# Two gated delta-rule layers on eight cores: gates made chunk by chunk, outputs summed over heads and finished an iteration late, table decoding and experts moved

## The chip, the cores and the metric

The kernel runs on the eight cores of one Trainium2 chip, as one program. Two cores share a batch of the input; each computes the layers for 512 positions and stores 256 of them. No core sends anything to another. The time is the device time of the slowest core in microseconds. Everything is float32.

## The reference

The input is x of 4 x 512 x 256. Two layers, each of an attention part and a feed-forward part that both read the same normalised x:

```python
xn = layernorm(x);  x = x + L0_attn(xn) + L0_ffn(xn)
xn = layernorm(x);  x = x + L1_attn(xn) + L1_ffn(xn)

# attention, 16 key heads and 32 value heads of 128, per value head:
q, k, v = silu(causal_conv4(xn @ W));  z = xn @ W_z
q, k = l2norm(q) / sqrt(128), l2norm(k)
beta = sigmoid(b);  g = -exp(A_log) * softplus(a + dt_bias)
for t:                                   # a state S of 128 x 128
    S = S * exp(g[t])
    u = (v[t] - k[t] @ S) * beta[t];  S = S + outer(k[t], u)
    o[t] = q[t] @ S
# layer 0: rmsnorm(o) * norm_weight * silu(z)
# layer 1: rmsnorm(o * silu(z)) * norm_w
out = (all heads) @ W_out

L0_ffn: mean over tokens -> softmax over 6 experts -> the best 2, gelu between W1 and W2
L1_ffn: weights w = lut[idx] from a table of 16 values;  (silu(x @ gate) * (x @ up)) @ down
```

## The kernel before

Each layer is a **prologue** (`prologue`) and a **loop** (`delta_attention`), in separate blocks with a barrier between them. A helper class `HeadProjections` serves both.

The prologue normalises and turns x, makes the decay gains, projects and convolves the keys of 16 heads (taps on ACT L713 and DVE L959, silu, products of keys with keys on PE L619), and inverts small triangular blocks of 32 x 32 on POOL (L1075, L1077). In layer 0 it then computes the six experts, all of them, weighted by 0 where not chosen (`hidden` L631, Gelu L792, `join_expert` L645), while ACT and DVE decode the second layer's table: `Decode` handles nine slices of 480 columns; for each ACT makes eight candidates (L140) and DVE merges them by the bits of the index (L149, L158), and SP stores the slice to DRAM. In layer 1 the prologue loads that table and runs the second feed-forward part. Last, the prologue projects and convolves the first four heads: five projections a head (q, two v, two gates z) in `project` (L239), taps on ACT (L248) and DVE (L265), silu (L271, L278). The gates go through DRAM (`store_gates` L222).

The loop has 16 iterations: 4 groups of 4 key heads (8 value heads) times 4 chunks of 128 tokens. A body, in PE's order: block products for the inverse (L1406 into `Z`, L1420 `dx`, turn of the keys L1358, turn of `W` L1430, L1436, turn of the queries L1367, L1449), products with the state (L1460, L1466), keys by queries (L1373), `y` (L1478), state update (L1486) and output (L1491), turn of the output (L1510), products with W_out (L1519), turn of the next values (L1387). Between these pieces PE projects one more head in each of the first 12 iterations (`fill`, L239), so that the next group's q, v and z are ready. A projection goes to one of two PSUM banks in turn, and may start when the one that was in the bank two before has been read: by the convolution on DVE, or by silu for a gate. The order within a head was z0, q, z1, v0, v1.

ACT, in order: copy of Z (L1584), silu of gate z0 (L278), scaling of the values by the key norm (L1567), first tap (L248), copy and four squares of the turned keys (L1553, L1541), copies of block results (L1589 to L1610), squares of the queries, copies of y (L1653) and of the output (L1658), squares of the output with a sum (L1669), scaling of the keys (L1579). DVE: updates of W (L1767), convolution (L265), norm columns and diagonals (L1706), scans of the decay (L1716), masks (L1724 to L1733), state (L1746), gate times output (L1755), denominators (L1809), and eight adds of scaled products to x (L1819), each with its own factor from POOL (a power to -0.5, L1873). x has four lanes, one for each head in a group, which are added up at the start of layer 1 (L995 to L998) and at the end (L1932 to L1935). The next iteration's first PE instruction waits for the adds of half the heads, the next but one (dx) for all.

In layer 1 only the last two chunks of a group give outputs, and the gate is applied before the norm (`gate_first`).

Engine names: PE TensorE, ACT ScalarE, DVE VectorE, POOL GpSimd, SP the engine that issues most DMAs. Each engine works through its instructions in program order, waits included.

## Time and profile before

| | |
|---|---|
| time, median of three runs (lowest, highest) | 1202.79 us (1202.55, 1256.41) |
| the profiled execution, its time | 1191.33 us |
| its span, slowest core | 1189.4 us |
| spans of the eight cores | 1172.6 to 1189.4 us |
| PE busy | 990.7 us (83%) |
| DVE busy | 893.8 us (75%) |
| ACT busy | 698.8 us (59%) |
| POOL busy | 457.1 us (38%) |
| DMA | 165.87 MB, mean 139 GB/s |

Prologue 0 runs to about 195 us, loop 0 from there to 657, prologue 1 to 799, loop 1 to the end. Busy shares are means over these stages; the views by stage and the timelines of one iteration tell more. Matmuls are pipelined, so that two durations in a row overlap a little: the distance from start to start is the cost of a piece. A float32 product shows as two records.

### The profile page before, as it was taken

What the parts mean: (1) busy time and instruction counts of PE and PEld (TensorE: products, weight loads), DVE (VectorE), ACT (ScalarE), POOL (GpSimd) and SP (SyncE); (2) the same over time, 40 slices, a digit from 0 to 9 for tenths busy, and PEclk for the clock granted to TensorE, in tenths of its full rate; (3) what the DMA queues carried; (4) which work ended last, traced back from release to release, by engine and by line L of the source; (5) the groups of instructions that cost most, each with busy time, mean ns of one, the idle gap of its engine ahead of it and who ended that gap; (6) DMA issues with size and microseconds to landing.
All of it is one profiled execution on the core that took longest, in us unless ns stands there. A gap on an engine that the chain in (4) does not pass through costs nothing. (4 is left out here: it accounts for less than half of the span.)

```text
span 1189.4 us, 20857 instructions; the slowest of 8 cores (1172.6 to 1189.4 us)
## 1 busy us (share of the span) xinstructions
PE 990.7 (83%) x6852; PEld 731.2 (61%) x6852; DVE 893.8 (75%) x1835; ACT 698.8 (59%) x2125; POOL 457.1 (38%) x625
## 2 busy tenths in 40 slices
PE   4867985899989998998888477965899799899786
PEld 3444632577667766776787344733676677577675
DVE  5778996788788877887754768575888887788663
ACT  2547973666576667666644244245766757765742
POOL 1157002366077517641121106416624933851020
PEclk9888987999999999999788788887999999999888
DMA  8585245644573446343420458456564465434530
GB/s 218 120 235 150 94 139 119 192 121 129 156 211 113 110 140 216 99 131 95 129 80 22 154 147 224 116 160 183 151 202 135 120 192 170 120 100 125 149 101 10
DMA packets 197275, 165.87 MB, mean 139 GB/s; under 512 B 101584, under 2 KB 168016, under 8 KB 195792
## 3 DMA queue, kind: packets, MB, share of 16 engines
q1 hardware_dynamic: 180272, 156.14, 46.0%
q10 hardware_dynamic: 16896, 8.39, 2.5%
q8 instruction: 56, 0.92, 0.3%
q14 instruction: 51, 0.42, 0.1%
HBM read 119.54 MB, written 44.92 MB: 138 GB/s over the span
## 5 line engine op out<-in xcount | busy, mean ns | idle before, releaser
L239 PE MATMUL pj_l<-xT,w_l 128*128 128x512 f32 (+2 forms) x480 | 211.9, 565 | 2.2 <-DVE q_all_l L265 2.2
L1873 POOL TENSOR_TENSOR fac_l<-den_l,powers 128x4 f32<-128x4 f32 x48 | 48.0, 1007 | 223.5 <-DVE den_l L1809 223.1
L239 PEld LDWEIGHTS pj_l<-xT,w_l 128*128 128x128 f32 x480 | 85.8, 199 | 52.8 <-issue 43.2
L1077 POOL TENSOR_TENSOR late_t_l<-late_t_l,late_step_l 128x30 f32<-128x30 f32 (+9 forms) x180 | 111.7, 621 | 14.1
L265 DVE SCALAR_TENSOR_TENSOR v_all_l<-pj_l,taps_l,v_all_l 128x511 f32<-128x511 f32 x144 | 106.7, 743 | 9.5 <-ACT v_all_l L248 6.1
L1865 POOL TENSOR_TENSOR qd_l<-q_all_l,row_runs_l 128x512 f32<-128x512 f32 x40 | 52.0, 1321 | 153.7 <-PE kk_l L1373 153.6
L1075 POOL TENSOR_TENSOR late_step_l<-late_k,late_t_l 128x30 f32<-128x30 f32 (+9 forms) x180 | 103.4, 575 | 13.0
L1767 DVE TENSOR_SCALAR W_l<-gb_l 32x128 f32<-32x128 f32 x128 | 36.8, 287 | 74.1 <-PE gb_l L1420 71.1
L1519 PE MATMUL gb_l<-wo_l,gT_l 128*128 128x256 f32 x384 | 89.6, 383 | 2.1 <-ACT Z_l L1669 2.1
L1653 ACT ACTIVATE y_l<-gb_l 128x512 f32<-128x512 f32 x64 | 37.6, 597 | 90.3 <-PE gb_l L1478 90.2
L608 PE MATMUL bk_l<-xT,wk_l 128*128 128x512 f32 x128 | 73.7, 709 | 19.2 <-DVE keys_l L959 19.2
L959 DVE SCALAR_TENSOR_TENSOR keys_l<-bk_l,key_taps_l,keys_l 128x511 f32<-128x511 f32 (+2 forms) x96 | 71.2, 747 | 22.0 <-ACT keys_l L713 19.6
L1819 DVE SCALAR_TENSOR_TENSOR x<-gb_l,fac_l,x 128x256 f32<-128x256 f32 x192 | 77.4, 476 | 7.8 <-POOL fac_l L1873 6.7
L1716 DVE TENSOR_TENSOR_SCAN decay_l<-row_gains_l,diag_b_l 128x512 f32<-128x512 f32 x64 | 82.0, 1320 | 0.1
L1519 PEld LDWEIGHTS gb_l<-wo_l,gT_l 128*128 128x128 f32 x384 | 69.8, 190 | 14.8 <-ACT Z_l L1669 6.8
L1478 PE MATMUL gb_l<-vn_l,X_l 128*128 128x128 f32 x512 | 66.4, 284 | 8.4 <-ACT X_l L1610 5.5
L1567 ACT ACTIVATE vn_l<-kk_l,ncol_l 128x128 f32<-128x128 f32 x256 | 69.8, 399 | 0.0
L1478 PEld LDWEIGHTS gb_l<-vn_l,X_l 128*128 128x128 f32 x512 | 62.4, 198 | 12.0 <-issue 8.1
L1852 POOL TENSOR_SCALAR late_t_l<-late_k 128x1024 f32<-128x1024 f32 x6 | 22.3, 3724 | 121.5 <-POOLq L88 121.5
L239 PE MATMUL bk_l<-xT,w_l 128*128 128x512 f32 (+2 forms) x160 | 63.3, 556 | 5.9 <-ACT z_out_l L278 3.5
L1783 DVE SCALAR_TENSOR_TENSOR vn_l<-gb_l,run,vn_l 128x128 f32<-128x128 f32 x192 | 52.3, 343 | 20.2 <-PE gb_l L1460 20.2
L1669 ACT ACTIVATE Z_l<-gb_l 128x128 f32<-128x128 f32 x192 | 50.1, 292 | 27.0 <-PE gb_l L1510 27.0
(206 smaller groups left out, 2365.3 us busy)
## 6 DMA issues: line engine op xcount, KB each, us to landing
w_l<-in_wx SPq DMA_DIRECT2D x32, 640.0 KB, 5.6
row_gains_l<-rows_dram SPq DMA_DIRECT2D x32, 512.0 KB, 6.3
row_runs_l<-rows_dram SPq DMA_DIRECT2D x32, 512.0 KB, 7.6
zT_l<-z_dram SPq DMA_DIRECT2D x24, 512.0 KB, 6.0
k_dram<-keys_l ACTq DMA_DIRECT2D x32, 256.0 KB, 3.0
kk_dram<-key_kkS_l SPq DMA_DIRECT2D x32, 256.0 KB, 3.1
z_dram<-z_out_l SPq DMA_DIRECT2D x32, 256.0 KB, 2.6
kT_l<-k_dram SPq DMA_DIRECT2D x32, 256.0 KB, 2.9
```

The source lines that it names most:

```text
L239: ins = self.nc.tensor.matmul(self.bank(a, t)[:, 0:HALO + SEQ - at], self.w[:, a % WEIGHT_RING, k, t, :], self.m.xT[:, k, at:], start=(k = ...
L265: self.nc.vector.scalar_tensor_tensor(out, src, self.taps[:, a, t, i:i + 1], out, ALU.mult, ALU.add).then_inc(self.tap if i else self.conv ...
L608: ins = nc.tensor.matmul(pk[:, h % 2, :], wk[:, G, b, k, :], xnT[:, k, :], start=(k == 0), stop=(k == KD - 1))
L959: nc.vector.scalar_tensor_tensor(out, pk[:, h % 2, 0:SEQ - back], taps[:, h, i:i + 1], out, ALU.mult, ALU.add).then_inc(key_tap if i else ...
L1075: ops.tensor_tensor(prod, bcast(K[:, j, j + 1:], 2, j), bcast(t[:, j, 0:j], 1, below), ALU.mult).then_inc(solve, 1)
L1077: ops.tensor_tensor(t[:, j + 1:, 0:j], t[:, j + 1:, 0:j], prod, ALU.subtract).then_inc(solve, 1)
L1478: ins = nc.tensor.matmul(gb[:, 0, g, bank(b)], X[:, g, bank(b)], vn[:, g, bank(b)], start=True, stop=True)
L1519: ins = nc.tensor.matmul(gb[:, b // 2, g, (b % 2) * DIM:(b % 2 + 1) * DIM], gT[:, g, bank(b)], wo[:, b, g, :], start=True, stop=True)
L1567: ins = nc.scalar.activation(vn[:, g, bank(b)], kk[:, g, bank(b)], ACT.Copy, scale=ncol[:, b:b + 1])
L1716: nc.vector.tensor_tensor_scan(decay[:, g, :], gains[:, g, :], diag_b[:, g, :], 0.0, ALU.mult, ALU.add).then_inc(decay_ok, 1)
L1783: ins = nc.vector.scalar_tensor_tensor(vn[:, g, bank(b)], gb[:, 0, g, bank(b)], m.run[:, c, head:head + 1], vn[:, g, bank(b)], ALU.mult, A ...
L1819: nc.vector.scalar_tensor_tensor(xt, gb[:, b // 2, g, (b % 2) * DIM:(b % 2 + 1) * DIM], fac[:, g, b:b + 1], xt, ALU.mult, ALU.add).then_in ...
```

## The change

- **Gates.** The two gate projections leave the per-head projections. In each iteration (layer 1: in the first two chunks) PE makes z0 and z1 for the four heads of the group and one chunk, from weights `wz` that are loaded a group at a time; z0 stands after the first block products, z1 after the turn of the keys. They take turns in the same two PSUM banks as the projections, in the order (z0, z1, v0, v1, next head's q). Silu writes them straight to `zT`; the way through DRAM goes.
- **Outputs.** The output comes token-major from PE (operands swapped), is squared from SBUF, and in the next iteration scaled by the factor on ACT (`scale_outputs`, eight instructions), turned on PE, gated, and multiplied by W_out with one accumulation over all eight heads; DVE adds once (`add_outputs`). x has no lanes any more. The first PE instruction of an iteration waits for the copy of the previous output only.
- **Key norms** come from the prologue: stored, loaded, turned, and a power over all heads at once on POOL. The four key squares, the norm columns and POOL's power in the loop go. The diagonals move from DVE to ACT (eight scalings of the identity, two iterations ahead).
- **Decoding** moves from prologue 0 to the last five iterations of loop 0, about two slices an iteration. One slice's candidates stand in ACT's order before the copies of y, the other's at the end of the body.
- **Prologue 0**: heads 0 to 3 are projected between the experts, and ACT alternates between them.

```diff
 class HeadProjections
+    def wait_for_bank(self, pe, a, t):
+        n = self.uses.index((a, t)) - len(self.banks)
+        if n >= 0:
+            b, u = self.uses[n]
+            if u in ("z0", "z1"):
+                pe.wait_ge(self.z_silu, self.z_made(b, int(u[1])) + 1)
+            else:
+                pe.wait_ge(self.conved, self.made(b, u) + 1)
...
 prologue, PE
+                def experts_and_heads():
+                    hidden(0)
+                    for e in range(EXPERTS):
+                        if e + 1 < EXPERTS:
+                            hidden(e + 1)
+                        if e < LANE:
+                            project_head(e)
+                        join_expert(e)
...
 prologue, ACT
+                    hidden_of(0)
+                    for e in range(EXPERTS):
+                        if e < LANE:
+                            start_head(e)
+                        if e + 1 < EXPERTS:
+                            hidden_of(e + 1)
...
 prologue, POOL
+                pool.wait_ge(norms_ok, 1)
+                nc.gpsimd.tensor_tensor(m.ncol[:, :], key_n2[:, :, :, :].rearrange("p G b c -> p (G b c)"),
+                                        m.powers[:, 0, 0:1].to_broadcast([P, HGROUPS * LANE * CHUNKS]),
+                                        ALU.pow).then_inc(ncol_ok, 1)
...
 delta_attention
+        uses = [(LANE, 0)]
+        for it in range(ITERS):
+            uses += [(it, "z0"), (it, "z1")] if makes_z(it) else []
+            uses += [(it + LANE, 1), (it + LANE, 2)] if it + LANE < KHEADS else []
+            uses += [(it + LANE + 1, 0)] if it + LANE + 1 < KHEADS else []
...
 loop body, PE
-                    if outs(it) > 0:
-                        pe.wait_ge(res_ok[0], LANE * outs(it) - LANE // 2)
+                    if outs(it) > 0 and gives(p):
+                        pe.wait_ge(evacuated[0], outs(it))
...
-                    fill(1)
+                    if makes_z(it):
+                        gates_of(it, 0)
+                    else:
+                        fill(1)
...
                     if not last:
                         keys_token_major(it + 1)
-                    fill(2)
+                    if makes_z(it):
+                        gates_of(it, 1)
+                    if outs(it) > 0 and gives(p):
+                        pe.wait_ge(evacuated[1], outs(it))
...
-                    fill(4)
+                    if makes_z(it):
+                        fill(2)
+                    if p >= 0 and gives(p):
+                        pe.wait_ge(ktok_cp, min(it + 2, ITERS))
+                        turn_outputs(p, 0)
...
+                    if p >= 0 and gives(p):
+                        project_out(p)
...
 loop body, ACT
                     copy_z32(it)
-                    if fill:
-                        heads.silu_z(act, a, 0)
+                    silu_z(it, 0)
                     scaled_values(it)
                     if fill:
                         heads.begin_conv(act, a, 0)
                     if not last:
-                        square_keys(it + 1)
-                    if fill:
-                        heads.silu_z(act, a, 1)
+                        copy_keys(it + 1)
+                    silu_z(it, 1)
...
                     copy_left(it)
+                    if p >= 0 and gives(p):
+                        scale_outputs(p)
                     if c > 0:
                         copy_corner(it)
...
+                    early, late_slice = slices_of(it)
+                    if late_slice is not None:
+                        if late_slice == 0:
+                            act.wait_ge(vtok_mm, 2 * (it + 1))
+                        look.make_pairs(act, late_slice)
...
+                    if gives(it):
+                        square_outputs(it)
                     if not last and (c + 1) % CHUNKS < CHUNKS - 1:
                         for g in range(GROUPS):
                             scaled_keys(it + 1, g)
+                    if it + 2 < ITERS:
+                        diagonals(it + 2)
+                    if late_slice is not None and late_slice + 1 < SLICES:
...
+                        look.make_pairs(act, late_slice + 1)
```

## Rows read from the trace of the kernel before

**Rows 1.** Busy time by stage: stretch, engines, PE's clock, DMA share, GB/s.

```profile
0.00:206.00 206.00, 147.71 (x474) 84.85 (x475) 159.48 (x287) 120.91 (x201) 54.04 (x78) 0.87 0.58 155
...
212.30:560.00 347.70, 331.51 (x2493) 242.38 (x2492) 279.41 (x592) 230.49 (x798) 171.22 (x226) 0.98 0.48 139
560.00:660.00 100.00, 83.05 (x729) 75.63 (x728) 60.77 (x154) 53.20 (x209) 18.94 (x17) 0.84 0.29 85
...
817.20:1101.40 284.20, 252.90 (x2135) 198.16 (x2134) 232.74 (x503) 188.10 (x630) 146.22 (x210) 0.98 0.50 147
```

**Rows 2.** Timeline of PE in iteration 9: start, us, engine, line, operation.

```profile
473.61 0.69 PE L1406 MATMUL gb_l<-Te_l,ap_l 128*64 128x64 f32 x16
474.22 1.99 PE L239 MATMUL pj_l<-xT,w_l 128*128 128x512 f32 x4
476.14 0.68 PE L1420 MATMUL gb_l<-Z_l,Xd_l 64*64 64x64 f32 x16
...
480.55 1.94 PE L239 MATMUL pj_l<-xT,w_l 128*128 128x512 f32 x4
...
486.64 1.95 PE L1466 MATMUL gb_l<-qd_l,S_l 128*128 128x128 f32 x16
488.43 1.06 PE L1373 MATMUL kk_l<-q_all_l,kT_l 128*128 128x128 f32 x8
```

**Rows 3.** The page's costliest groups: busy us, mean ns of one, idle before.

```profile
L1873 POOL TENSOR_TENSOR fac_l<-den_l,powers 128x4 f32<-128x4 f32 x48 | 48.0, 1007 | 223.5 <-DVE den_l L1809 223.1
...
L1865 POOL TENSOR_TENSOR qd_l<-q_all_l,row_runs_l 128x512 f32<-128x512 f32 x40 | 52.0, 1321 | 153.7 <-PE kk_l L1373 153.6
...
L1519 PE MATMUL gb_l<-wo_l,gT_l 128*128 128x256 f32 x384 | 89.6, 383 | 2.1 <-ACT Z_l L1669 2.1
```

**Rows 4.** Timeline of ACT in iteration 9; in brackets the idle time before.

```profile
474.34 0.38 ACT L1584 ACTIVATE Z_l<-gb_l 128x256 f32<-128x256 f32 x1 [1.10 <-PE gb_l L1406]
474.62 0.59 ACT L278 ACTIVATE z_out_l<-pj_l 128x512 f32<-128x512 f32 x1
475.10 2.19 ACT L1567 ACTIVATE vn_l<-kk_l,ncol_l 128x128 f32<-128x128 f32 x8
477.10 0.76 ACT L248 ACTIVATE q_all_l<-pj_l,taps_l 128x512 f32<-128x512 f32 x1
...
499.31 2.47 ACT L1579 ACTIVATE ke_l<-ktok_l,decay_l 128x128 f32<-128x128 f32 x8
```

**Rows 5.** The same of DVE, the convolution of the query head.

```profile
478.14 2.31 DVE L265 SCALAR_TENSOR_TENSOR q_all_l<-pj_l,taps_l,q_all_l 128x511 f32<-128x511 f32 x3
```

**Rows 6.** Timelines of ACT and DVE in prologue 0, one slice decoded.

```profile
136.65 5.53 ACT L140 ACTIVATE q_all_l<-lane_tt_l,lut_l,lut_step_l 128x480 f32<-128x480 f32 x8
...
146.09 4.35 DVE L158 COPY_PREDICATED pairs_l<-v_all_l,pairs_l 128x480 f32<-128x480 int32 x7
```

**Rows 7.** Timelines of PE and ACT in prologue 0, at the experts.

```profile
111.70 3.60 PE L631 MATMUL bk_l<-xT,w_l 128*88 128x512 f32 x8
...
102.63 1.28 ACT L792 ACT_TABLE_LOAD   x1
103.92 1.26 ACT L792 ACTIVATE v_all_l<-bk_l,w_l 88x512 f32<-88x512 f32 x2
```

**Rows 8.** The waits: who waited for whom, us in total, times, longest.

```profile
ACT z_out_l L278 <- DMA z_dram<-z_out_l: 15.7, 6, 4.9
```

**Rows 9.** Timeline of PE in iteration 3, around an idle time.

```profile
307.48 0.92 PE L1367 MATMUL kk_l<-eye,q_all_l 128*128 128x128 f32 x4 [1.58 <-ACT q_all_l L271]
308.20 3.34 PE L239 MATMUL pj_l<-xT,w_l 128*128 128x512 f32 x4
```

**Rows 10.** Timelines of PE and DVE at the end of loop 0.

```profile
651.08 0.61 PE L1510 MATMUL gb_l<-eye,Z_l 128*128 128x128 f32 x4
...
654.23 3.23 DVE L1819 SCALAR_TENSOR_TENSOR x<-gb_l,fac_l,x 128x256 f32<-128x256 f32 x8
```

**Rows 11.** Groups by line: one of the three adds that join the lanes.

```profile
L998 DVE TENSOR_TENSOR x<-x 128x1024 f32<-128x1024 f32 x1 | 1.2, 1225 | 0.0
```

More of the change, by code:

```diff
@@ L528, in _ @@
                         heads.load_weights(sp, a + WEIGHT_RING)
-                    for g in range(GROUPS):
-                        heads.store_gates(sp, a, g)
                     if a == BLOCKS_OUT[L]:
@@ L1339, in body @@
                         load_blocks(it + 1)
-                    if a < KHEADS:
-                        for g in range(GROUPS):
-                            heads.store_gates(sp, a, g)
+                    if early is not None:
+                        look.store(sp, m, early)
+                        if early + 2 < SLICES:
+                            look.load(sp, d, early + 2)
+                    if not last and c == CHUNKS - 1:
+                        load_gate_weights(G + 1)
                     if not last:
@@ L1348, in body @@
                     late_stores(it)
+                    if c == 0 and G > 0:
+                        load_out_weights(G)
                 steps(body)
+                if L == 0:
+                    look.store(sp, m, SLICES - 1)
+                    for i in range(2):
+                        sp.wait_ge(look.stored[i], 16 * len(range(i, SLICES, 2)))
             @block.tensor
@@ new lines, in silu_z @@
+                def silu_z(it, g):
+                    if (it, "z%d" % g) not in uses:
+                        return
+                    G, c = divmod(it, CHUNKS)
+                    act.wait_ge(heads.z_mm, heads.z_made(it, g) + 1)
+                    if gate_first and G > 0:
+                        act.wait_ge(gate_ok[g], (CHUNKS - out_at) * (G - 1) + c + 1)
+                    if not gate_first and it > 1:
+                        act.wait_ge(gate_ok[g], it - 1)
+                    nc.scalar.activation(zT[:, z_slot(it), g, :], heads.bank(it, "z%d" % g),
+                                         ACT.Silu).then_inc(heads.z_silu, 1)
@@ new lines, in square_outputs @@
+                def square_outputs(it):
+                    for g in range(GROUPS):
+                        act.wait_ge(evacuated[g], outs(it) + 1)
+                        if outs(it) > 0:
+                            act.wait_ge(den_ok[g], outs(it))
+                        for b in range(LANE):
+                            ins = nc.scalar.activation(squares[:, g, bank(b)], o_tok[:, g, bank(b)], ACT.Square,
+                                                       accum_out=ss_o[:, g, b:b + 1])
+                        ins.then_inc(o_sq[g], 1)
@@ new lines, in scale_outputs, with copy_turned @@
+                def scale_outputs(p):
+                    for g in range(GROUPS):
+                        act.wait_ge(fac_ok[g], outs(p) + 1)
+                        for b in range(LANE):
+                            ins = nc.scalar.activation(o_tok[:, g, bank(b)], o_tok[:, g, bank(b)], ACT.Copy,
+                                                       scale=fac[:, g, b:b + 1])
+                        ins.then_inc(scaled_ok[g], 1)
+                def copy_turned(p, g):
+                    act.wait_ge(oT_mm[g], outs(p) + 1)
+                    if outs(p) > 0:
+                        act.wait_ge(out_mm, outs(p))
+                    nc.scalar.activation(gT[:, g, :], kk[:, 0, :], ACT.Copy).then_inc(gT_ok[g], 1)
@@ L1761, in body @@
                     fill = a < KHEADS
+                    p = it - 1
+                    due = p >= 0 and gives(p)
+                    if due:
+                        denominators(p)
                     dve.wait_ge(dx_mm, it + 1)
@@ L1786, in body @@
                             ins.then_inc(r_ok[g], 1)
+                    if due and not gate_first:
+                        gate(p, 1)
                     if not last:
@@ L1858, in body @@
                 def body(it, G, c):
-                    last = it == ITERS - 1
+                    if it > 0 and gives(it - 1):
+                        factors(it - 1)
                     late_columns(nc.gpsimd, pool, it)
```

655 lines of the change are left out of this document (328 added, 327 removed).

## The prediction

> **What bounds the kernel now.** Start with the busy time by stage [rows 1]. Loop 0 in its first twelve iterations (212.3 to 560) has PE busy 331.5 of 347.7 us at a granted clock of 0.98, DVE 279, ACT 230: 28.98 us an iteration, and PE is the bound. In prologue 0 (the first 206 us) DVE is the fullest engine, 159 us; loop 0's last four iterations (560 to 660) have no engine above 83 us, and there the order of the waits sets the time. Loop 1 lies between (PE 253 of 284).
>
> Then read one full iteration as timelines, iteration 9 (chunk 1). PE goes from one piece to the next without a gap [rows 2]: I call its first matmul group, at 473.61, time 0. Pitches (start to next start): blocks 0.61, a projection 1.9 (474.22 to 476.14), 16 records of 128 columns 1.79 (486.64 to 488.43). The output products take 89.6 us for 24 iterations, 3.7 each, with 2.1 us idle ahead of them in all [rows 3]. The pieces sum to 28.4 us, so the chunk-1 iteration has no slack on PE. ACT in the same iteration [rows 4]: copy of Z at +0.73, silu of the first gate at +1.01, eight value scalings from +1.49, first tap of the query head at +3.49, end at +4.25. DVE convolves that head from +4.53 to +6.84 [rows 5], and PE's next piece that needs its bank, the projection at +6.94 [rows 2], finds it free 0.1 us before. That margin is the thing to watch.
>
> **The change part by part.** Let T be the end of the last output product of an iteration on PE, Z the start of the next iteration.
>
> *Prologue 0.* Nine slices of decoding leave: 8 ACT instructions, 5.53 us, each [rows 6], about 50 us in all, and on DVE seven merges in 4.35 us plus masks. That looks like 50 to 60 us, but the stage is then held by PE: six experts with hidden products of 3.60 us [rows 7] and second products of as much, and twelve projections of 1.9 [rows 2], are 43 + 23 = 66 us, from 98 on, which is 164. I add 5 for stalls (the first Gelu wait, 2.5 as now; prepare(2), prepare(3) now ahead of the first convolution; ACT in order, so expert e+1's Gelu waits behind head e's convolution) and 1.3 for the sum: 170 against 194.6 now, **-24** (bounds -30 without a stall, -10 with 3 us more at each hand-over). The eight gate projections, the z stores and ACT's waits on them (15.7 us in the two prologues [rows 8]) go as well; they lie inside this difference.
> Gelu and Silu now alternate: nine table loads where there were two. A load lasted 1.28 us and the next activation ran straight behind it [rows 7]: seven more are 9 us, beside a PE that works 66 us while ACT needs some 38; I take 0 above the stalls. The Trainium skill, "ScalarE: Activation LUTs", section "Table sets: the hidden batching unit", says to batch activations by set, and its section on the cost of a load adds a drain for 2.66 us a switch, which would make 19 us of it; the trace shows the load alone, and both fit beside PE.
>
> *Starts of the loops.* Key squares, norm columns and diagonals no longer stand between the landing of the keys and the scan. Four squares (0.28 each), three short DVE operations and two diagonals of 0.7 are some 3 to 4 us by the rows of a running iteration; the landing of the gains is what is late next. **-3.5** in loop 0, **-4** in loop 1, an estimate (bounds 0 and -6 each).
>
> *Loop 0, eleven filled iterations before the decoding.* PE's work hardly changes: two gate projections of 16 records of 128 columns (1.79) for two of 1.9, the same output products, now of the iteration before. Its floor is 28.3 us at chunks 1 and 2, 24.7 at chunk 0 (no state products), 26.5 at chunk 3, 27 on average. So the removed tail (squares, POOL's power, 1.0 us each [rows 3], the eight adds on DVE) was not on the path here, and at most 2 us an iteration can be gained. What is added is a wait. With two banks of PSUM, gate product z1 takes the bank of the head's query projection, so PE has to wait in its order, behind dx and the key transposes, for DVE's convolution of that head. And this one comes later than now:
>  - ACT's end of the iteration gets eight diagonal scalings (2.47 for eight like them [rows 4]) behind squares and key scalings; it ends at T+8.0. PE needs 3.6 (products) + 1.85 (projection) + 0.95 (value transposes) = 6.4 to Z, so the copy of Z starts at Z+1.65 instead of +0.73. It is done before z0 is (0.61 + 1.8 = +2.4).
>  - Silu of z0 waits for z0: +2.6. Value scalings +3.1 to +5.1, so PE's key transposes run at +4.2 (1.2 us late) to +4.7.
>  - First tap +5.1 to +5.85, convolution 2.3 us to +8.2. z1 starts at +8.25: PE stood 3.5 us. Queued behind z1: the turn of W, z64, queries, both value projections and all that follows; ACT waits with silu of z1.
>  - v projection to +13.4, tap, copy_left to +14.6, then eight scalings of outputs 2.4 to +17.0, and only then the corner copy, +17.8, for which the state products wait: PE loses another 1.4.
> Sum at chunks 1 and 2: 28.3 + 1.2 + 3.55 + 1.5 = 34.6; the same walk gives 32.0 at chunk 0 and 33.9 at chunk 3 (silu of the last query head adds 1). Eleven iterations, the first without outputs behind it (27): 27 + 103.1 + 135.1 + 101.2 = 366 against 319 (212.3 to 531.3): **+47**. Bounds: -24 (PE's floor in all) and +83. The upper one is the clock: after a gap of 1.58 us a projection took 3.34 instead of 1.9 [rows 9], and the unfilled iterations run at 0.84 [rows 1]. A 3.5 us gap could do that each time, 1.5 to 3.3 us more; I take none, since ACT's chain covers part of it.
>
> *Loop 0, the last five, with the decoding.* ACT gets 50 us of pairs (two slices an iteration), 2.4 each for scaling and diagonals, and four times two gate silus; key squares go. ACT's own sum is 53.2 [rows 1] and 18.4 for iteration 11, plus 50, plus 19 = 141, against a stretch of 126.2 (531.3 to 657.5). So +15 is the floor. The order costs more: the second slice's 5.5 us stand at the end of ACT's iteration, before the copy of Z for which PE waits with dx. ACT ends at T+13, Z is at T+4.6, so dx starts at Z+8.9. Then, as above, scalings to +17.9, squares, 5.5 us of pairs, and only then y's copy at +25: periods 35.6, 34.2, 36.1 (wo's scaling too), 34.2. The last is 22 to its T and then 19: final merge 5, denominators, power 2, scaling 1.2, turn, gate, products 3.6 to 5, add; now it is 6.4 from T (651.1) to the last add's end at 657.5 [rows 10]. In all 181: **+55** (bounds +15, +75).
>
> *Prologue 1.* The join of x on DVE (three adds of 1.2 [rows 11]) and the longest wait on a z store (4.9 [rows 8]) go: **-8**. New at the end of both prologues is a power of 128x64 on POOL for all heads' norms (turned on PE, with its own store and load; both hidden beside the convolutions); no row shows one. 128x4 took 1.007 us [rows 3]. Below it costs nothing beside the last silus; if it goes by element it is 16 us, of which some 14 stand. I take the fixed cost, as POOL's 128x512 multiply takes only 1.3 [rows 3], and keep both ends.
>
> *Loop 1.* z only at chunks 0 and 1, outputs of chunk 2 and 3 move into 3 and 0. The same walk gives 26.5, 24.3, 22.3, 24.2 = 97.3 a group against 94.7 (284.2 over three groups [rows 1]): **+8**. Chunk 2 gains 5, chunk 0 loses 6. Last group and end: **+13** (end 11 longer, since the output is finished after the loop). Final join gone: **-2**.
>
> Sum: -24 - 3.5 + 47 + 55 - 8 - 4 + 8 + 13 - 2 = +81.5. The profiled execution took 1191.3 us (span 1189.4); 1272.8 in its terms. The median of the runs is 11.5 above it, so **1284**.
>
> **The rivals.**
>  - *The bank is free in time.* If ACT or DVE run the query head's taps before Z+4.2, z1 doesn't wait and loop 0 runs at PE's floor, -24 instead of +47; with the last five at ACT's floor (+15) and the rest as above: 1203 - 24 - 3.5 - 24 + 15 - 12 + 8 + 13 - 2 = 1173. For it: ACT is done with the first tap at +4.25 now, and some slack of its chain could move up. Against: begin_conv stands behind silu of z0 on ACT, in order. It decides below a stall of 1.0 us an iteration. Chance 0.10.
>  - *The decoding hides.* Pairs fill ACT's idle time in the last five, +15 for +55: 1244. For: ACT is idle half of that stage. Against: ACT is in order and dx waits behind the pairs. 0.17.
>  - *The clock falls in each filled iteration.* +3.3 in eleven: 1320. The Trainium skill, "TensorE: Matmul & The Clock Gate", has activity releasing a clock that is halved by default; by that rule the added gap works against this change, and the z products in the last four iterations for it. 0.13.
>  - *The power goes by element*: up to 14 a prologue, in the first beside experts: 1300. 0.12.
>  - *Stalls of half the size*, in both places: 1203 + 30 = 1233, partly within 2%. 0.13.
>
> **How the numbers follow.** My forecast has the rest, 0.35, and lies with the clock, the power and the hidden decoding on the slower side. About 2% (24 us) is what a measurement can tell from no change. Faster by over 2% (below 1179): 0.09. Within 2% (to 1227): 0.13, half of the half-size stalls and what of the first rival falls short. Slower: 0.78. The range from 1208 to 1325 leaves out the first rival and a little at the top.
>
> **What would show each step.** Loop 0's iterations by the start of the block products: 34.6 at chunk 1 if I am right, 28.3 if the bank is free; in the waits, PE at its projection line released by DVE's convolution, once an iteration, 3 to 4 us. ACT busy at 3/4 or more in the last five iterations and PE's dx there released by ACT's copy of Z. Prologue 0 ending near 170. Wrong would I be if the period of filled iterations stays below 29, if the last five take under 150, or if prologue 0 ends before 160.

## The result, and the profile after

The changed kernel takes 1388.77 us in the median (1388.48 to 1389.8), 1.155 times the kernel before, with an interval of 1.152 to 1.158. That is 186 us more; the forecast was 81.5 more (1284), in a range that ended at 1325. Slower was right, the size was less than half of it. Some executions of either kernel are slow ones, in which the cores of one die show a lower granted clock: every ratio here leaves them out, every median keeps them.

The head of the page, with the spans of the cores, and the busy time by stage. The stretches are prologue 0 with the start of loop 0, eleven filled iterations, the last five, prologue 1 with the start of loop 1, three groups of loop 1, and the last group with the end; columns as in [rows 1].

```profile
span 1386.3 us, 21256 instructions; the slowest of 8 cores (1370.9 to 1386.3 us)
...
PE 1051.5 (76%) x7174; PEld 794.8 (57%) x7174; DVE 760.2 (55%) x1513; ACT 818.3 (59%) x2325; POOL 424.8 (31%) x593
```

```profile
0.00:194.90 194.90, 137.62 (x455) 78.79 (x455) 113.03 (x196) 84.21 (x144) 69.83 (x94) 0.85 0.51 129
194.90:594.50 399.60, 330.68 (x2535) 270.27 (x2534) 200.50 (x412) 250.45 (x806) 144.97 (x204) 0.89 0.36 86
594.50:802.60 208.10, 143.68 (x1105) 125.94 (x1104) 111.69 (x242) 142.71 (x402) 18.63 (x17) 0.79 0.29 66
802.60:964.50 161.90, 99.11 (x365) 63.28 (x365) 102.92 (x169) 64.28 (x120) 60.25 (x84) 0.79 0.55 149
964.50:1278.60 314.10, 260.11 (x2063) 189.32 (x2062) 194.98 (x401) 218.00 (x662) 121.04 (x188) 0.94 0.46 119
1278.60:1386.30 107.70, 80.34 (x661) 67.24 (x660) 37.08 (x93) 58.64 (x193) 10.11 (x9) 0.84 0.25 59
```

DVE has 134 us less to do than before, ACT 120 more, PE 61 more for about the same products: its clock in the filled iterations (those in which PE also projects a head) is 0.89 where it was 0.98 in [rows 1]. Set against the kernel before, with the terms of the forecast:

| stage | before, us | after, us | difference | forecast |
|---|---|---|---|---|
| prologue 0 and start of loop 0 | 212.3 | 194.9 | -17.4 | -27.5 |
| eleven filled iterations | 319.0 | 399.6 | +80.6 | +47 |
| last five iterations | 126.2 | 208.1 | +81.9 | +55 |
| prologue 1 and start of loop 1 | 159.7 | 161.9 | +2.2 | -12 |
| three groups of loop 1 | 284.2 | 314.1 | +29.9 | +8 |
| last group and end | 88.0 | 107.7 | +19.7 | +11 |
| sum | 1189.4 | 1386.3 | +196.9 | +81.5 |

No stage came out as short as forecast: of the 115 us between the two sums, 34 lie in the eleven filled iterations, 27 in the last five, 22 in the three groups of loop 1, 14 in prologue 1, 10 in prologue 0 and 9 at the end.

Iteration 9, which the forecast had at 34.6 us, takes 36.5 (520.98 to 557.52). PE's timeline, to be held against [rows 2]:

```profile
520.98 0.69 PE L1469 MATMUL gb_l<-Te_l,ap_l 128*64 128x64 f32 x16
521.60 2.05 PE L1428 MATMUL pj_l<-xT,wz_l 128*128 128x128 f32 x16
523.58 0.68 PE L1483 MATMUL gb_l<-Z_l,Xd_l 64*64 64x64 f32 x16
525.46 0.63 PE L1378 MATMUL kk_l<-eye,kT_l 128*128 128x128 f32 x4 [1.20 <-ACT vn_l L1611]
529.43 3.75 PE L1428 MATMUL pj_l<-xT,wz_l 128*128 128x128 f32 x16 [3.34 <-DVE q_all_l L263]
533.11 0.66 PE L1496 MATMUL gb_l<-eye,W_l 64*128 64x64 f32 x8
...
540.95 2.05 PE L1530 MATMUL gb_l<-S_l,kT_l 128*128 128x128 f32 x16 [1.12 <-ACT X_l L1701]
```

And ACT's, against [rows 4], with DVE's convolution of the query head, against [rows 5]:

```profile
520.73 2.43 ACT L1622 ACTIVATE diag_b_l<-eye,beta 128x128 f32<-128x128 f32 x8
523.07 0.37 ACT L1675 ACTIVATE Z_l<-gb_l 128x256 f32<-128x256 f32 x1
523.69 0.60 ACT L1635 ACTIVATE zT_l<-pj_l 128x512 f32<-128x512 f32 x1 [0.26 <-PE pj_l L1428]
524.18 2.17 ACT L1611 ACTIVATE vn_l<-kk_l,ncol 128x128 f32<-128x128 f32 x8
526.18 0.75 ACT L246 ACTIVATE q_all_l<-pj_l,taps_l 128x512 f32<-128x512 f32 x1
...
526.96 2.32 DVE L263 SCALAR_TENSOR_TENSOR q_all_l<-pj_l,taps_l,q_all_l 128x511 f32<-128x511 f32 x3 [1.42 <-ACT q_all_l L246]
```

The three waits are the ones of the forecast, where it put them: 1.20 ahead of the key transposes (forecast 1.2), 3.34 ahead of z1 (3.55), 1.12 ahead of the state products (1.5 in the sum). What the sum lacks is in the duration of z1: 3.75 us for the same sixteen products that z0 does in 2.05. PE's granted clock in three stretches of it (the last 1.9 us of the wait, z1, what follows; columns as above) is 0.50, 0.50 and 0.96, that is the lower level of 1.2 GHz already during the wait and for all of z1:

```profile
527.50:529.40 1.90, 0.00 (x0) 0.00 (x1) 1.83 (x4) 0.00 (x0) 1.69 (x3) 0.50 1.01 209
529.40:533.10 3.70, 3.67 (x16) 3.48 (x16) 2.50 (x2) 0.00 (x0) 3.44 (x4) 0.50 0.56 140
533.10:540.00 6.90, 6.73 (x57) 3.75 (x56) 2.32 (x4) 5.52 (x15) 3.04 (x5) 0.96 0.15 23
```

### The profile page after: what moved, and what is told of

Read it like the earlier page. It is cut to its first block and busy times, and to the rows that moved or that the text cites. A ratio compares the mean times of both kernels' runs of the same rounds, so it can differ in the third digit from the quotient of the medians.

```text
span 1386.3 us, 21256 instructions; the slowest of 8 cores (1370.9 to 1386.3 us)
## 1 busy us (share of the span) xinstructions
PE 1051.5 (76%) x7174; PEld 794.8 (57%) x7174; DVE 760.2 (55%) x1513; ACT 818.3 (59%) x2325; POOL 424.8 (31%) x593
## 5 line engine op out<-in xcount | busy, mean ns | idle before, releaser
L1965 POOL TENSOR_TENSOR fac_l<-den_l,powers 128x4 f32<-128x4 f32 x48 | 48.1, 1014 | 337.6 <-DVE den_l L1865 337.5
L237 PE MATMUL pj_l<-xT,w_l 128*128 128x512 f32 (+1 forms) x288 | 140.4, 612 | 1.2 <-DVE q_all_l L263 1.2
L1428 PE MATMUL pj_l<-xT,wz_l 128*128 128x128 f32 x512 | 90.9, 350 | 39.2 <-DVE q_all_l L263 39.2
L1428 PEld LDWEIGHTS pj_l<-xT,wz_l 128*128 128x128 f32 x512 | 84.5, 258 | 43.2 <-issue 28.4
L1635 ACT ACTIVATE zT_l<-pj_l 128x512 f32<-128x512 f32 x48 | 28.6, 595 | 119.8 <-PE pj_l L1428 82.7
L1449 PE MATMUL kk_l<-wo_l,gT_l 128*128 128x256 f32 x384 | 90.6, 391 | 1.7 <-DVE gT_l L1858 0.9
L1622 ACT ACTIVATE diag_b_l<-eye,beta 128x128 f32<-128x128 f32 x256 | 77.9, 388 | 20.6 <-PEq L85 20.6
L1449 PEld LDWEIGHTS kk_l<-wo_l,gT_l 128*128 128x128 f32 x384 | 73.7, 197 | 12.1 <-issue 2.5
L237 PEld LDWEIGHTS pj_l<-xT,w_l 128*128 128x128 f32 x288 | 53.8, 204 | 37.7 <-issue 32.4
L1530 PE MATMUL gb_l<-S_l,kT_l 128*128 128x128 f32 x384 | 59.8, 320 | 18.8 <-ACT X_l L1701 18.8
L1530 PEld LDWEIGHTS gb_l<-S_l,kT_l 128*128 128x128 f32 x384 | 55.2, 228 | 24.8 <-ACT X_l L1701 24.0
```

Source lines behind the costliest of these rows:

```text
L237: ins = self.nc.tensor.matmul(self.bank(a, t)[:, 0:HALO + SEQ - at], self.w[:, a % WEIGHT_RING, k, t, :], self.m.xT[:, k, at:], start=(k = ...
L1428: ins = nc.tensor.matmul(to[:, bank(b)], tiles.wz[:, k, g, b, :], m.xT[:, k, at:at + P], start=(k == 0 and b == 0), stop=(k == KD - 1), sk ...
L1449: ins = nc.tensor.matmul(kk[:, 0, 0:DIM], gT[:, g, bank(b)], wo[:, b, g, :], start=(g == 0 and b == 0), stop=(g == GROUPS - 1 and b == LAN ...
L1530: ins = nc.tensor.matmul(gb[:, 0, g, bank(b)], kT[:, it % 2, b, :], S[:, it % 2, g, bank(b)], start=True, stop=True)
L1622: ins = nc.scalar.activation(diag_b[:, g, bank(b)], eye, ACT.Copy, scale=m.beta[:, c, n:n + 1])
```

## The experiments

The kernel before took 1190 to 1196 us in the medians beside these runs, not 1202.8, so times are compared by their ratio to it, and where it is a question of a few us by the stages of the profiled executions. The spread of these must be kept in mind: the changed kernel run again had a ratio of 1.168 for 1.155 and a span of 1391.7 us for 1386.3, its cores lie 15 and 21 us apart in the two, and iteration 3 of loop 0 takes 35.6 us in both of its traces and in e5's, and 39.6 in those of e6, e7 and e10, whose edits do not touch it. So ratios closer than about 0.013 are not told apart, nor are stages by less than some 4 us.

| run | median of all runs, us | ratio to before (interval) | span, us |
|---|---|---|---|
| changed kernel | 1388.8 | 1.155 (1.152 to 1.158) | 1386.3 |
| e9, the same again | 1393.9 | 1.168 (1.153 to 1.182) | 1391.7 |
| e1, z1 in z0's bank | 1293.6 | 1.086 (1.079 to 1.094) | 1290.1 |
| e2, the gap filled | 1360.6 | 1.142 (1.134 to 1.151) | 1365.6 |
| e3, diagonals moved | 1399.3 | 1.175 (1.163 to 1.186) | 1396.1 |
| e4, outputs scaled later | 1375.3 | 1.155 (1.142 to 1.168) | 1368.4 |
| e5, little decoding | 1360.4 | 1.140 (1.136 to 1.145) | 1358.3 |
| e6, norms early | 1381.9 | 1.160 (1.157 to 1.163) | 1380.0 |
| e7, experts first | 1397.6 | 1.172 (1.168 to 1.176) | 1401.5 |
| e8, silu of z0 later | 1352.4 | 1.135 (1.131 to 1.139) | 1350.2 |
| e10, second slice later | 1379.0 | 1.155 (1.140 to 1.169) | 1368.3 |
| e11, all moves | 1258.4 | 1.057 (1.049 to 1.064) | 1255.2 |
| e12, all, silu between | 1250.3 | 1.046 (1.036 to 1.055) | 1249.0 |

> The changed kernel itself, unedited, on the chip of the next two runs, as their measure: 1380 to 1392, since the kernel before took 1190 to 1196 on the chips of the last two sets where it took 1202.8 at first.

It came out at 1393.9, 2 us above that range.

### The bank (e1)

```diff
-        return self.banks[self.uses.index((a, t)) % len(self.banks)]
+        return self.banks[self.at_bank[self.uses.index((a, t))]]
...
+            if t == "z1" and (b + LANE, 1) in self.uses:
+                self.at_bank.append(self.at_bank[-1])
+            elif uses:
+                self.at_bank.append(1 - self.at_bank[-1] if i else 0)
```

> The changed kernel, in both loops, with gate product z1 of a filled iteration in the bank of z0 instead of the query head's; the order of every engine stays. Theory (z1 stands because its bank is the one that DVE still convolves from, and then runs at the lower clock): in iteration 9 the idle 3.34 us ahead of z1 and about 1.9 us of its 3.75 go, z1 now waits for ACT's silu of z0, which ends long before; PE reaches the value projection with the query bank free or up to 0.5 us short. That is 4.5 to 5.2 us in each of iterations 1 to 11 of loop 0, and half as often in loop 1: 1388.5 - 50 - 15 = about 1320 (1310 to 1340), the filled chunk-1 iteration at 31 to 32 us. Rival (ACT's chain sets the period, the bank wait only takes up its slack): the wait moves to the value projection or to the corner copy, under 1 us an iteration is won, 1375 to 1390.

It took 1293.6 us; the span fell by 96 us, more than forecast. PE in iteration 9 of this run:

```profile
475.69 0.63 PE L1387 MATMUL kk_l<-eye,kT_l 128*128 128x128 f32 x4 [1.20 <-ACT vn_l L1620]
476.15 1.95 PE L1437 MATMUL pj_l<-xT,wz_l 128*128 128x128 f32 x16
478.03 0.46 PE L1505 MATMUL gb_l<-eye,W_l 64*128 64x64 f32 x8
...
485.81 2.05 PE L1539 MATMUL gb_l<-S_l,kT_l 128*128 128x128 f32 x16 [1.12 <-ACT X_l L1710]
```

The wait ahead of z1 is gone, z1 takes 1.95, the other two waits stay at 1.20 and 1.12, and no new one came. The iteration takes 31.2 us, 5.4 less. The surplus over the forecast is in iterations where the clock had stayed low longer, and in one that the forecast left out: iteration 7 (chunk 3) went from 39.6 to 30.7, and iteration 11, the first with decoding, which still projects a head and has the same wait, from 40.1 to 31.4. The eleven filled iterations take 338.6 for 399.6, the three groups of loop 1 292.3 for 314.1. The rival, ACT as the one that sets the period, is out.

### The clock behind a wait (e2)

```diff
+                    if L == 0 and a < KHEADS:
+                        for r in range(7):
+                            for b in range(LANE):
+                                nc.tensor.transpose(gb[:, 1, 0, bank(b)], kT[:, (it + 1) % 2, b, :], eye)
```

> The changed kernel with 28 transposes of 128x128 added on PE in each filled iteration of loop 0, behind the key transposes and ahead of z1; they write a bank that nobody reads at that point, and take about 3.1 us of the 3.34 us in which PE stands. Theory (z1 takes 3.75 us instead of 2.05 because PE stood ahead of it): z1 at full clock again, some 1.7 to 1.9 us an iteration less although PE does more, and in the chunk-3 iterations the pieces at the lower clock behind z1 (3.62 and 3.78 us for projections) as well: 1388.5 - 20 = about 1368 (1360 to 1375). Rival (z1 is slow because it shares a port or a bank with DVE or ACT at that moment): z1 stays at 3.7 us and the time at 1388 or above.

```profile
503.78 3.22 PE L1491 MATMUL gb_l<-eye,kT_l 128*128 128x128 f32 x28
507.28 2.02 PE L1428 MATMUL pj_l<-xT,wz_l 128*128 128x128 f32 x16 [0.28 <-DVE q_all_l L263]
509.23 0.46 PE L1500 MATMUL gb_l<-eye,W_l 64*128 64x64 f32 x8
```

With 3.2 us of work that nobody reads in the place of the wait, z1 takes 2.02 us instead of 3.75 and iteration 9 takes 34.6. The eleven iterations take 374.4 for 399.6; the whole, 1360.6 us. So 25 of the 34 us by which the forecast missed this stage are the clock, and the rival of e2, that z1 is slow beside what DVE and ACT do at that moment, is out. The Trainium skill, "TensorE: Matmul & The Clock Gate", section "What's actually happening", has activity release a clock that is halved otherwise. By that rule, filling the gap gives the clock back, and the run agrees: 2.02 us for 3.75.

### ACT's order (e3, e4, e8)

The first moves ACT's eight diagonals from the end of the iteration to behind the copy of the keys:

```diff
                         copy_keys(it + 1)
+                    if 0 < it < ITERS - 1:
+                        diagonals(it + 1)
...
-                    if it + 2 < ITERS:
-                        diagonals(it + 2)
```

> The changed kernel with the eight diagonals of ACT (2.4 us) taken from the end of the iteration and put, one iteration later, behind the copy of the next keys, where ACT stood 5.8 us. Theory (ACT's tail makes Z's copy late, so key transposes wait 1.20 us and the query head's tap is late by as much): the 1.20 us wait goes, the wait ahead of z1 stays near 3.3 since both move up together; 1.2 us in each of iterations 1 to 11 and some in loop 1, 1388.5 - 13 - 8 = about 1367 (1360 to 1375). Rival: DVE's scan of the next gains waits for the diagonals now and everything behind it on DVE moves down; no gain or a loss, 1385 to 1400.

It won nothing: 1399.3 us, as its rival had it, and my reason for it fell. Two rows of ACT and one of PE in iteration 9:

```profile
524.70 0.39 ACT L1675 ACTIVATE Z_l<-gb_l 128x256 f32<-128x256 f32 x1 [0.89 <-PE gb_l L1469]
526.67 0.60 ACT L1635 ACTIVATE zT_l<-pj_l 128x512 f32<-128x512 f32 x1 [1.59 <-PE pj_l L1428]
```

```profile
528.45 0.63 PE L1378 MATMUL kk_l<-eye,kT_l 128*128 128x128 f32 x4 [1.20 <-ACT vn_l L1611]
```

The copy of Z came early, as meant, and then ACT stood 1.59 us, because the silu of z0 waits for PE to make z0, and the value scalings stand behind it. So the key transposes still wait exactly 1.20: that wait comes from the place of the silu, not from ACT's long tail. In loop 1 its three groups took 323.9 for 314.1, the iterations of chunk 3 some 2.5 us more; which wait that is was not followed up.

e8 tests that, with the silu of z0 behind the value scalings and the first tap:

```diff
                     copy_z32(it)
-                    silu_z(it, 0)
                     scaled_values(it)
                     if fill:
                         heads.begin_conv(act, a, 0)
+                    silu_z(it, 0)
```

> The changed kernel with ACT's silu of z0 behind the value scalings and the query head's first tap instead of ahead of both. After the run that moved the diagonals, the theory is that the 1.20 us wait of the key transposes comes from this silu, which waits for PE's z0, and not from ACT's tail: values are scaled from Z+2.1 instead of +3.2, the key transposes wait 0.1 us, the query head's convolution ends 1.1 to 1.2 us earlier, z1 starts that much earlier: 1.2 us in each of iterations 1 to 11 and in the six chunk-0 and chunk-1 iterations of loop 1, about 1370 (1365 to 1376). Rival: the tail of ACT holds the copy of Z at +1.7 and all else, under 0.3 us an iteration, within 4 us of 1388.5.

```profile
517.77 0.63 PE L1378 MATMUL kk_l<-eye,kT_l 128*128 128x128 f32 x4 [0.33 <-ACT vn_l L1611]
521.71 3.49 PE L1428 MATMUL pj_l<-xT,wz_l 128*128 128x128 f32 x16 [3.31 <-DVE q_all_l L263]
```

The first wait fell from 1.20 to 0.33, the second stayed at 3.31, both pieces 0.9 us earlier. The median is 1352.4, 36 less, where 18 were forecast: 11 in the filled iterations as expected, 9 in iterations 11 to 14, 9 in the groups of loop 1, 7 in the last. Moving one call in ACT's order is worth a fifth of what the change costs.

e4 moves the eight scalings of the outputs behind the corner copy:

```diff
-                    if p >= 0 and gives(p):
-                        scale_outputs(p)
                     if c > 0:
                         copy_corner(it)
+                    if p >= 0 and gives(p):
+                        scale_outputs(p)
```

> The changed kernel with ACT's eight scalings of the outputs (2.4 us) behind the corner copy instead of ahead of it, and PE's first turn of the outputs behind the state products. Theory (the state products wait 1.1 us for the corner copy because the scalings stand ahead of it): that wait goes in the chunk-1 and chunk-2 iterations, 1.1 us in 8 of loop 0 with state products, and as much where loop 1 has both: 1388.5 - 10 = about 1378 (1370 to 1384). Rival: the turn of the outputs and the tap of the next value head are late instead, within 3 us of 1388.5 or above.

The 1.12 us wait went, and in iteration 9 nothing came of it (36.5 us as before): PE waits 0.32 for the state's values, and the pieces behind z1 (W's products 1.12 for 0.68) stay at the lower clock longer. Iterations 10 and 7 got shorter, 35.5 for 37.0 us and 36.1 for 39.6. In the traces the filled iterations take 6 us less than in the changed kernel and the three groups of loop 1 3 less; the two times, 1370.6 and 1380.0, lie far apart, and the ratio is 1.155, the same as the changed kernel's. So a gain of about the forecast size is likely, and not shown.

### The decoding (e5, e10)

Iteration 13, with a decoding of two slices beside it, had been put at 36.1 us and takes 39.3. ACT and PE in the changed kernel:

```profile
672.00 2.43 ACT L1622 ACTIVATE diag_b_l<-eye,beta 128x128 f32<-128x128 f32 x8
676.38 2.82 ACT L137 ACTIVATE w_l<-late_t_l,lut_l,lut_step_l 128x480 f32<-128x480 f32 x4 [1.95 <-DVE late_t_l L125]
679.10 2.80 ACT L137 ACTIVATE q_all_l<-late_t_l,lut_l,lut_step_l 128x480 f32<-128x480 f32 x4
681.81 0.36 ACT L1675 ACTIVATE Z_l<-gb_l 128x256 f32<-128x256 f32 x1
```

```profile
682.27 1.12 PE L1483 MATMUL gb_l<-Z_l,Xd_l 64*64 64x64 f32 x16 [7.64 <-issue]
```

PE stands 7.6 us ahead of dx while ACT makes the pairs of the second slice; before that ACT waits 1.95 us for DVE's top bit. That wait I had not counted. e5 keeps every instruction of the decoding, but short, in its three methods; the rest of the table stays undecoded, so its output is wrong:

```diff
-        n = self.width(s)
+        n = 8
```

> The changed kernel with the table's decoding cut to the first 8 of 480 columns of every slice: every instruction and wait stays, ACT's pairs, DVE's masks and merges only get short (the rest of the table is left undecoded, so loop 1's second product uses wrong numbers of the same shape). Theory (two slices of 5.5 us of pairs stand in ACT's order on the path of each of the last five iterations): periods from 40.1, 37.4, 39.3, 40.2 to some 29 each, the end as well some 10 shorter: 1388.5 - 50 = about 1338 (1325 to 1350). Rival (they stand beside the wait for outputs, gates and halved clock that is there anyway): 10 to 20 us in all, 1370 to 1378.

```profile
673.28 0.68 PE L1483 MATMUL gb_l<-Z_l,Xd_l 64*64 64x64 f32 x16 [2.43 <-issue]
```

Iteration 13 falls to 31.8 us, iterations 11 to 14 together from 157.0 to 136.6, the last one with the end of the loop from 51.2 to 39.1; 1360.4 us in all, 28 less where 50 were expected and the rival had 10 to 20: between the two. So the decoding's length is worth some 32 us of the 82 by which this stage grew. The bank's wait in iteration 11, by e1, is another 9. The other 40 were not taken apart by a run. What may stand in them: two gate products of 2 us an iteration, where the kernel before had none after iteration 11, ACT's scalings and diagonals, and waits with the lower clock behind them. The forecast had the pairs as nearly the whole.

e10 moves the pairs of the second slice behind the copy of the keys in the next iteration:

```diff
-                        look.make_pairs(act, late_slice + 1)
...
                         copy_keys(it + 1)
+                    if early is not None:
...
+                        look.make_pairs(act, early)
                     silu_z(it, 1)
```

> The changed kernel with ACT's pairs of the second slice of each of the last iterations (5.5 us) moved from ahead of the next copy of Z to behind the copy of the keys of that next iteration. Theory (dx waits 7.6 us in iteration 13 because the pairs stand ahead of Z's copy; cut to almost nothing, the decoding gave back 31 us of profile time, of which that wait is 5.2 us in each of four iterations): the wait ahead of dx falls from 7.6 to about 2, the pairs lie partly under the gate product and the turn of W, 3 to 5 us less in each of four iterations: 12 to 20 us less than the changed kernel beside it. Rival (ACT is in order, and everything behind the pairs, copy_right and Z's second copy above all, is now late by the same 5.5 us): within 4 us of it.

```profile
672.48 0.68 PE L1483 MATMUL gb_l<-Z_l,Xd_l 64*64 64x64 f32 x16 [0.17 <-issue]
...
682.46 0.78 PE L1515 MATMUL gb_l<-X_l,Z_l 64*64 64x64 f32 x16 [4.33 <-ACT Z_l L1680]
...
698.10 1.16 PE L1558 MATMUL gb_l<-y_l,ke_l 128*128 128x128 f32 x8 [3.39 <-ACT y_l L1761]
```

The wait ahead of dx fell from 7.64 to 0.17 us, and 4.33 came back at the second copy of Z, 3.39 at the copy of y. Iteration 13 takes 37.5 for 39.3, iterations 11 to 14 148.3 for 157.0, the last one with the end of the loop 48.1 for 51.2. Both theories hold in part: 12 us of the stage are won, the rest of the waits moved. The ratio, 1.155 beside the 1.168 of e9 on the same chip, agrees in direction, but the intervals overlap. ACT is in order, and neither of the two places tried is free for 5.5 us.

### The prologues (e6, e7)

The end of prologue 1 in the changed kernel, POOL and then DVE in the loop's block:

```profile
936.01 10.52 POOL L1049 TENSOR_TENSOR ncol<-key_n_l,powers 128x64 f32<-128x64 f32 x1 [33.82 <-DVE key_n_l L982]
...
948.29 0.48 DVE L1938 MEMSET Te_l<- 128x512 f32 x1 [11.28 <-PEq L85]
```

The power of 128x64 takes 10.52 us, and nothing else runs under it. e6 makes it two heads earlier:

```diff
-                    if a == LANE - 1:
+                    if a == 1:
                         turn_norms()
...
-                    if a == LANE - 1:
+                    if a == 1:
                         norm_columns()
```

> The changed kernel with PE's turn of the key norms ahead of the second head of each prologue instead of the fourth, and DVE's norm columns behind the second head's convolutions, so POOL's power of 128x64 (10.5 us in both prologues of the profile) runs under two heads of convolutions. Theory (the power is the last thing of prologue 1 and lies under the last expert's products in prologue 0): prologue 1 is 10 us shorter, prologue 0 the same: about 1378.5 (1376 to 1381). Rival (the block's end waits for something else, such as the stores, anyway): within 3 us of 1388.5.

```profile
928.05 10.52 POOL L1049 TENSOR_TENSOR ncol<-key_n_l,powers 128x64 f32<-128x64 f32 x1 [23.05 <-DVE key_n_l L982]
...
943.20 0.48 DVE L1938 MEMSET Te_l<- 128x512 f32 x1 [2.38 <-PEq L85]
```

DVE's wait for the end of the block fell from 11.28 to 2.38 us, and from iteration 15 to loop 1 it is 200.4 us for 213.1. The median is 7 us lower; the ratio, 1.160, doesn't show it, it is the stage that does. e7 undoes the interleaving:

```diff
                         if e + 1 < EXPERTS:
                             hidden(e + 1)
-                        if e < LANE:
-                            project_head(e)
                         join_expert(e)
+                    for a in range(LANE):
+                        project_head(a)
```

> The changed kernel with the interleaving undone: all six experts, then the four first heads. Two table loads of ACT instead of nine. Theory (PE's 66 us of products were filled by interleaving, while the heads alone are bound by DVE's convolutions at 7 us a head): experts to about 142, four heads to 170, their last convolution to 175, and POOL's power exposed behind it to 186: prologue 0 some 10 us longer, about 1399 (1393 to 1404). Rival (the alternating tables and ACT's order cost as much as the filling brings; seven loads of 1.28 us are 9): the same within 3 us, or up to 8 us less.

1397.6 us, loop 0 starting at 202.6 for 194.9. As forecast, but not all for the reason given: the last expert's product ends at 141.3 and PE's last projection at 167.1, and what ends the prologue is POOL's power again:

```profile
171.97 10.53 POOL L1048 TENSOR_TENSOR ncol<-key_n_l,powers 128x64 f32<-128x64 f32 x1 [65.32 <-DVE key_n_l L981]
```

The heads are through at 172.4; the interleaved prologue ends at 174.4 behind its last expert. So the interleaving as such gained nothing that this run shows. It covers the power. (Experts first with the norms early was not run.)

### All moves together (e11, e12)

e11 has the edits of e1, e4, e6, e8 and e10.

> The changed kernel with z1 in z0's bank, the silu of z0 behind the scalings and the first tap, the outputs' scalings behind the corner copy, the norms turned early and the second slice's pairs later, all together. Theory (in a filled iteration the waits were 1.2, 3.34 with 1.9 for the clock, and 1.1 us, and nothing else stands above PE's 28.4): filled iterations of chunk 1 at 28.5 to 29.5 us, as before the change; loop 0's filled part back to about 325; the last five still 55 to 65 us longer than before, prologue 0 about 19 shorter; 1235 to 1260 in all, slower than before by 3 to 5%. Rival (removing the stalls one by one shifts them to ACT, which works 24.5 of 36.5 us): filled iterations at 30 or above and 1265 to 1285.

1258.4 us. The total lies in its range, but its reason failed: the filled iterations of chunks 1 and 2 are at 31.1 to 32.7 (iteration 1 at 36.3), not at 28.5 to 29.5. On this the rival, with 30 or above, was right. With both gate products in one bank, z1 waits for the silu of z0, and e8 had made just that one later.

```profile
479.69 3.16 PE L1437 MATMUL pj_l<-xT,wz_l 128*128 128x128 f32 x16 [1.44 <-ACT zT_l L1643]
...
512.37 2.02 PE L1437 MATMUL pj_l<-xT,wz_l 128*128 128x128 f32 x16 [1.44 <-ACT zT_l L1643]
```

e12 puts the silu of z0 between the value scalings and the first tap:

> All moves as in the run before, with the silu of z0 between the value scalings and the query head's first tap. Theory (in that run z1 waits 1.44 us for this silu, since both gate products now use one bank, and the longer gap costs clock in some iterations): silu of z0 0.7 us earlier, z1's wait 1.44 to about 0.7, filled chunk-1 iterations 0.7 us less where the clock stayed whole and up to 2 where it fell: 10 to 20 us in both loops, 1238 to 1250, still slower than the kernel before by 3% or more. Rival (the query head's tap, now 0.6 us later, moves the wait to the value projection): 1255 to 1262.

```profile
505.83 2.02 PE L1437 MATMUL pj_l<-xT,wz_l 128*128 128x128 f32 x16 [0.87 <-ACT zT_l L1643]
```

1250.3 us, 138 less than the changed kernel, filled iterations at 30.6 in chunks 1 and 2, iteration 1 apart. The wait of z1 fell to 0.87 for the forecast 0.7; the 8 us in the median are below the forecast of 10 to 20. By stage against the kernel before: prologue 0 15 us shorter, eleven filled iterations 334.5 (15 longer), from there to loop 1 333.2 (47 longer), its three groups 284.7 (the same), the end 12 longer: 60 in all. That is the price of the change with these waits taken out or made shorter, and it is still 4.6% slower than before. No run shows that the rest can't be avoided.

## Why the prediction was right, and where it failed

The direction, the wait at the bank and the wait behind the decoding were right. What failed is the size, and mostly in terms that were taken at nothing or at their lower end: the clock behind the waits, ACT's wait for the top bit, POOL's power by element. The clock's rival was priced alone at 1320 and the power's alone at 1300. Both came, if not in full, and a range that ended at 1325 had no room for the two together, nor for the last five beyond their upper bound of +75.

**The bank of the query head: right.** The wait stands where it was put, 3.34 us for 3.55, with the two smaller ones beside it; with the clock held up (e2) the iteration takes the 34.6 us of the sum. That it agrees to the tenth is luck: the waits, with the work that fills one of them, are 5.8 us there for the 6.25 of the sum, and the rest is 28.8 for 28.3. That the bank is the cause, e1 shows. The walk had also said that the silu waits for z0 at Z+2.4; e3 was built on ACT's tail instead, and failed for it.

**The clock: the term that failed.** The upper bound named 1.5 to 3.3 us an iteration (from [rows 9]), the sum took none, "since ACT's chain covers part of it". It covers none: 1.7 to 1.8 us in z1, and some 4 more in iterations of chunk 3 (3, in some traces, and 7), where PE waits once more and two projections run at the lower level too. Iteration 7 of the changed kernel:

```profile
463.63 3.62 PE L237 MATMUL pj_l<-xT,w_l 128*128 128x512 f32 x4
...
468.23 3.78 PE L237 MATMUL pj_l<-xT,w_l 128*128 128x512 f32 x4
```

e2 prices the clock at 25 us in the filled iterations of loop 0 alone. The rival of 1320 us was the better forecast of this term.

**Iterations 0 and 1.** They take 31.5 and 40.1 us where the walk had 27 and 34.6. In iteration 0 that is, beside the waits that the walk has, the lower clock (z1 in 3.78 us, the products of y in 3.04 for 1.95) and a wait of 1.90 for the queries' squares. And as no output products stand in iteration 0, PE reaches iteration 1 early and waits 3.3 us ahead of dx, until ACT's tail is through and Z copied. The walk let the full products of every iteration cover part of ACT's tail; here there are none.

**The last five: mis-sized, 82 for 55.** The wait ahead of dx and its cause are as forecast (PE's dx at Z+10.3 for Z+8.9, with ACT's 1.95 us wait for the top bit between). But the lower clock stands behind it, in iteration 13 with 1.12, 3.16, 3.06 and 2.61 us for pieces that take 0.68, 1.95, 2.05 and 1.95. Iteration 11, put at 35.6 us, takes 40.1, of which e1's bank gives 8.7 back. And the last iteration, taken as 22 us to its last output product, has the same wait (7.6) and takes 33.6; what follows took 17.6 for 19.

**POOL's power: the wrong end.** It was taken at its fixed cost of 1 us; it takes 10.5, and in prologue 1 nothing covers it. This is most of the 14 us that prologue 1 missed. The other end, 16 us by element, was nearer.

**Prologue 0: -17.4 for -27.5.** The prologue itself gave -18.9 for -24, the start of the loop +1.5 for -3.5. PE waited 3.7 and 3.2 us for Gelus, with 5.3 to 6.1 us for hidden products behind the waits instead of 3.6. A table load, which the forecast took at nothing, stands straight ahead of each of these Gelus on ACT, so it is part of the wait:

```profile
157.88 1.28 ACT L776 ACT_TABLE_LOAD   x1
```

```profile
160.00 6.11 PE L613 MATMUL bk_l<-xT,w_l 128*88 128x512 f32 x8 [3.72 <-ACT hidden_l L776]
```

The start of the loop won nothing: PE waits 10.2 us there for the keys to land from DRAM (12.5 before), and DVE for the products of keys.

**Loop 1: +30 for +8.** By chunk, the second group took 29.1, 27.3, 23.9 and 25.9 us where the walk had 26.5, 24.3, 22.3 and 24.2. At chunks 0 and 1 it is the same pair as in loop 0, a wait and then the lower clock (3.65 us for 1.98); e1 alone gives 22 us back here.

```profile
1103.63 3.65 PE L1424 MATMUL pj_l<-wz_l,xT 128*128 128x512 f32 x4 [2.33 <-DVE q_all_l L263]
```

What makes chunks 2 and 3 some 1.6 us longer than the walk was not tested; at the end of chunk 2 PE waits 2.25 us for `ap` from DVE, a wait that the kernel before has at the end of chunk 1 only.

## What to carry to other kernels

A wait that you put into a full engine's order costs its own length and then the clock of what follows: price it at both levels before calling one of them unlikely. When something takes a new turn in a ring of two banks, look at who must empty its bank and where that one stands in line; using the bank of the piece whose reader is done first was worth 96 us of the span here. Waits taken out one at a time don't add up: a move that helps alone can hold the next (e8 with e1), so walk the order again after each.

## What the runs showed of the hardware

POOL's power grows with the elements: 1.01 us for 128x4 and 10.52 for 128x64, by these two sizes some 0.16 us a column on top of 0.4 (an estimate). After waits of 1.20 and 1.12 us the next piece ran at full clock (0.63 and 2.05 us), after 2.33 and 3.34 at the lower level; in iteration 8 the piece behind a wait of 2.15 us took 1.16, against 1.06 at full clock; after the same wait of 1.44 us a gate product took 3.16 us in one iteration of e11 and 2.02 in the next. So the length of the wait alone does not tell which level the next piece gets. More work on PE made the kernel faster, by 1 to 2%.
